# Rotary embedding on VectorE alone, and filler products three to one around the turning of the maxima, in a fused two-attention block

## The edit

Rope moves to VectorE alone: both sine halves and the cosine products are one function (`rope_products`), the sum another (`rope_sum`), and in the cross-attention other work stands between them. GpSimd keeps only the key biases and the reciprocal roots there. The filler products around `turn_maxima` are divided 3 ahead and 1 behind it, where they were 2 and 2; those of keys and values are cut into four steps of 256 columns, and the last step of the first tile goes behind the first pair. In the self-attention `kv_out` stands one half-maximum later, and one `weigh` stands behind the last `divide`.

```diff
@@ gpsimd @@
-                def sines(m):
-                    for t in range(NT):
-                        pool.wait_ge(qk_ok, at(m, 2, t + 1))
-                        turned(nc.gpsimd, t, 0).then_inc(rsin_ok, 1)
                 def cross(b):
                     mean_to_rstd(b + 1, 0)
-                    sines(b + 1)
                     key_biases(b + 1)
@@ tensor @@
-                def gate_up(b, m, bank, parts=(0, 1)):
-                    for part in parts:
-                        for kt in range(NT):
...
+                def gate_up(b, m, bank, steps=range(4)):
+                    for step in steps:
+                        part, kt = divmod(step, NT)
...
-                def keys_and_values(n, tt, kts):
-                    return project(KV_BANKS[tt], 0, tt, srcT, w_min, L, 2 * L, kts)
+                def keys_and_values(n, tt, steps):
+                    for step in steps:
+                        part, kt = divmod(step, NT)
+                        m = project(KV_BANKS[tt], part * L, tt, srcT, w_min, (1 + part) * L, L, (kt,))
+                    return m
@@ tensor, self_attention: fill @@
-                                keys_and_values(n, 0, (0,))
+                                keys_and_values(n, 0, (0, 1))
                         if (where, g) == ("turned", 0) and tail:
-                            keys_and_values(n, 0, (1,)).then_inc(kv_ps, 1)
+                            keys_and_values(n, 0, (2,))
                         if (where, g) == ("first pair", 0) and tail:
                             pe.wait_ge(upd_ok, at(b, 2, 2))
                             turn(FILL, upd, updT_ps)
+                            keys_and_values(n, 0, (3,)).then_inc(kv_ps, 1)
                         if (where, g) == ("second pair", 0) and tail:
                             pe.wait_ge(updT_ok, b + 1)
-                            gate(b, 0, (0, 1))
+                            gate(b, 0, (0, 1, 2))
                         if (where, g) == ("turned", 1) and tail:
-                            gate(b, 0, (2, 3))
+                            gate(b, 0, (3,))
                         if (where, g) == ("second pair", 1) and tail:
-                            gate(b, 1, (0, 1))
+                            gate(b, 1, (0, 1, 2))
                         if (where, g) == ("turned", 2) and tail:
-                            gate(b, 1, (2, 3)).then_inc(gate_ps, 1)
+                            gate(b, 1, (3,)).then_inc(gate_ps, 1)
                         if (where, g) == ("second pair", 2) and tail:
                             pe.wait_ge(z_ok, at(b, 2, 2))
-                            keys_and_values(n, 1, (0,))
+                            keys_and_values(n, 1, (0, 1, 2))
                         if (where, g) == ("turned", 3) and tail:
-                            keys_and_values(n, 1, (1,)).then_inc(kv_ps, 1)
+                            keys_and_values(n, 1, (3,)).then_inc(kv_ps, 1)
@@ tensor, cross_attention: fill (last_fill likewise) @@
                             if g == 0 and ahead:
                                 pe.wait_ge(v_ok, n + 1)
                             pe.wait_ge(hid_ok, at(f, MT, 5 + g))
-                            gate_up(f, 5 + g, GU_BANKS[5 + g], parts=(0,))
+                            gate_up(f, 5 + g, GU_BANKS[5 + g], steps=(0, 1, 2))
                         if where == "turned" and g >= 1 and rest:
-                            gate_up(f, 4 + g, GU_BANKS[4 + g], parts=(1,))
+                            gate_up(f, 4 + g, GU_BANKS[4 + g], steps=(3,))
@@ vector @@
-                def rope(m, tt):
+                def rope_products(m, tt):
                     dve.wait_ge(qk_ok, at(m, 2, tt + 1))
-                    turned(nc.vector, tt, 1)
-                    nc.vector.tensor_tensor(QKc[:, tt, :], QK[:, tt, :], rope_cos[:, tt, :], ALU.mult).then_inc(rcos_ok, 1)
-                    dve.wait_ge(rcos_ok, at(m, 2, tt + 1))
-                    dve.wait_ge(rsin_ok, at(m, 2, tt + 1))
+                    for e in range(2):
+                        turned(nc.vector, tt, e)
+                    nc.vector.tensor_tensor(QKc[:, tt, :], QK[:, tt, :], rope_cos[:, tt, :], ALU.mult).then_inc(rope_ok, 1)
+                def rope_sum(m, tt):
+                    dve.wait_ge(rope_ok, at(m, 2, tt + 1))
                     nc.vector.tensor_tensor(QS[:, tt, :, 0:HD], heads(QKc[:, tt, :]), heads(QKr[:, tt, :]),
                                             ALU.add).then_inc(qp_ok, 1)
@@ vector, self_attention @@
                     update(b)
+                    gain(n + 2)
+                    maxima(n, 0, 1, 0)
                     kv_out(n, 0)
-                    gain(n + 2)
-                    for half in range(2):
-                        maxima(n, 0, 1, half)
+                    maxima(n, 0, 1, 1)
...
                     weigh(n + 1, 5)
-                    weigh(n + 1, 6)
                     clear(0)
                     divide(n, 0, 3)
+                    weigh(n + 1, 6)
@@ vector, cross_attention @@
                     qk_add(n, 0)
+                    rope_products(n, 0)
                     qk_add(n, 1)
-                    rope(n, 0)
                     maxima(b, 1, 1, 0)
+                    rope_sum(n, 0)
                     add_v(n)
                     maxima(b, 1, 1, 1)
-                    rope(n, 1)
+                    rope_products(n, 1)
+                    rope_sum(n, 1)
```

More of the change, by code:

```diff
@@ L810, in build @@
             X1_ok, X1T_ps, X1T_ok = sem2("X1_ok"), sem2("X1T_ps"), sem2("X1T_ok")
-            qkv_ps, qk_ok, v_ok, rsin_ok, rcos_ok, qp_ok = (sem2(n) for n in
-                ("qkv_ps", "qk_ok", "v_ok", "rsin_ok", "rcos_ok", "qp_ok"))
+            qkv_ps, qk_ok, v_ok, rope_ok, qp_ok = (sem2(n) for n in
+                ("qkv_ps", "qk_ok", "v_ok", "rope_ok", "qp_ok"))
             QKT_ps, QKT_ok = sem2("QKT_ps"), sem2("QKT_ok")
@@ L994, in _ @@
                 mean_to_rstd(0, 1)
-                pool.wait_ge(rope_in, 32)
-                sines(0)
                 pool.wait_ge(qp_ok, 2)
@@ L1312, in turn_values @@
                     m.then_inc(Og_ps, 1)
-                def gate_up(b, m, bank, parts=(0, 1)):
-                    for part in parts:
-                        for kt in range(NT):
[L1318 to L1323, removed]
+                def gate_up(b, m, bank, steps=range(4)):
+                    for step in steps:
+                        part, kt = divmod(step, NT)
+                        if m == 0 and step == 0:
+                            pe.wait_ge(X3T_ok, b + 1)
+                        c0 = part * HID + m * P
+                        i_ = nc.tensor.matmul(ps[bank][:, part * C:(part + 1) * C], w_gu[:, kt, c0:c0 + P],
+                                              X3T[:, kt, :], start=(kt == 0), stop=(kt == 1))
+                    if 3 in steps:
                         i_.then_inc(gu_ps, 1)
@@ L1473, in last_fill @@
                             pe.wait_ge(hid_ok, at(f, MT, 6 + g))
-                            gate_up(f, 6 + g, GU_BANKS[6 + g], parts=(0,))
+                            gate_up(f, 6 + g, GU_BANKS[6 + g], steps=(0, 1, 2))
                         if where == "turned" and g in (1, 2):
-                            gate_up(f, 5 + g, GU_BANKS[5 + g], parts=(1,))
+                            gate_up(f, 5 + g, GU_BANKS[5 + g], steps=(3,))
                         if (where, g) == ("turned", 3):
@@ L1522, in _ @@
                 for tt in range(NT):
-                    keys_and_values(0, tt, (0, 1)).then_inc(kv_ps, 1)
+                    keys_and_values(0, tt, range(4)).then_inc(kv_ps, 1)
                 pe.wait_ge(X1_ok, 1)
@@ L1926, in _ @@
                     qk_add(0, tt)
-                    rope(0, tt)
+                    rope_products(0, tt)
+                    rope_sum(0, tt)
                 add_v(0)
```

## The program it belongs to

```python
x = rmsnorm(tokens, attn_norm_w)
scale, shift = split(modulation @ film_w.T + film_b, 2)
x = x * (1 + 0.1 * tanh(scale)) + shift
q, k, v = split(x @ qkv_w.T + qkv_b, 3)
q, k = apply_rope(q), apply_rope(k)   # even*cos - odd*sin, even*sin + odd*cos
tokens = tokens + masked_attn(q, k, v) @ out_w.T + out_b          # self-attention
query, src = rmsnorm(tokens), rmsnorm(seq_tokens)
attended = masked_attn(query @ wq.T + bq, src @ wk.T + bk, src @ wv.T + bv) @ mha_out_w.T + mha_out_b
update = attended * valid_rows                                    # cross-attention
gate = sigmoid(concat(tokens, update) @ gate_w.T + gate_b)
tokens = tokens + gate * update
g, val = split(rmsnorm(tokens) @ gu_w.T + gu_b, 2)
out = tokens + silu(g) * val @ down_w.T + down_b                  # FFN
```

## Where the time went without the edit

| | before |
|---|---|
| time, median of 3 | 1721.77 us |
| profiled execution, its time / its span | 1711.56 / 1709.7 us |
| TensorE (PE) busy | 1570.0 us, 92% |
| VectorE (DVE) busy | 1186.0 us, 69% |
| ScalarE (ACT) busy | 853.8 us, 50% |
| GpSimd (POOL) busy | 307.5 us, 18% |
| chain that ended last | PE 50%, issue 13%, DVE 12%, ACT 8%, POOL 1% |
| granted TensorE clock, mean | 0.981 of full speed |

### Its profile

One profiled execution on the slowest core, in us unless ns is written; L12 is line 12 of the kernel. 1 busy time (PEld: TensorE's weight loads), 2 busy tenths in 40 slices (PEclk: granted clock), 3 DMA queues, 4 the chain that ended last, 5 costly groups with the idle time before them and its releaser, 6 DMA issues.

```text
span 1709.7 us, 33668 instructions
## 1 busy us (share of the span) xinstructions
PE 1570.0 (92%) x11982; PEld 1065.6 (62%) x11982; DVE 1186.0 (69%) x2823; ACT 853.8 (50%) x1596; POOL 307.5 (18%) x492
## 2 busy tenths in 40 slices
PE   6899995778999999999999999999999999999998
PEld 5666662345666666666666666666666666666666
DVE  2599996557767676767676767676767676767653
ACT  4588883334545454545454545454545454545452
POOL 4366662010101010102020202020202020202010
PEclk9999997689999999999999999999999999999999
DMA  6344443011010101010101010101010101010100
GB/s 205 132 172 177 179 172 142 26 34 50 8 59 6 58 7 58 6 58 6 58 6 58 6 58 6 58 6 57 7 54 11 50 14 48 16 47 17 46 13 13
DMA packets 39713, 94.33 MB, mean 55 GB/s; under 512 B 4928, under 2 KB 20704, under 8 KB 39424
## 3 DMA queue, kind: packets, MB, share of 16 engines
q1 hardware_dynamic: 36496, 85.95, 14.4%
q0 software_dynamic: 2176, 7.22, 1.2%
q10 hardware_dynamic: 1008, 0.73, 0.1%
HBM read 56.14 MB, written 37.75 MB: 55 GB/s over the span
## 4 chain that ended last, share of the span: by engine, by line
PE 50%; issue 13%; DVE 12%; ACT 8%; POOL 1%; ACTq 0%; DVEq 0%; POOLq 0%
PE bank L1246 11%; PE bank L1321 10%; PE bank L1226 9%; ACT Pt L1049 6%; PE bank L1332 5%; PE bank L1241 3%; DVE QS L1688 3%; DVE QX L1688 3%; PE bank L1269 3%; PE bank L1301 2%; PE bank L1340 2%; PE bank L1235 1%; PE bank L1219 1%; DVE QKc L1655 1%; PE bank L1310 1%
## 5 line engine op out<-in xcount | busy, mean ns | idle before, releaser
L1049 ACT ACTIVATE Pt<-bank 128x1024 f32<-128x1024 f32 x256 | 262.2, 1024 | 247.4 <-PE bank L1246 247.4
L1246 PE MATMUL bank<-QKT 32*128 32x256 f32 x2048 | 296.5, 407 | 24.3 <-ACT Pt L1049 10.1
L1241 PE MATMUL bank<-QKT 32*128 32x256 f32 x2048 | 275.2, 406 | 2.6 <-ACT QKT L1037 2.6
L1246 PEld LDWEIGHTS bank<-QKT 32*128 32x128 f32 x2048 | 178.2, 187 | 150.8 <-ACT Pt L1049 72.8
L1321 PE MATMUL bank<-X3T,w_gu 128*128 128x256 f32 x1024 | 250.9, 384 | 12.3 <-DVE VP L1664 11.6
L1321 PEld LDWEIGHTS bank<-X3T,w_gu 128*128 128x128 f32 x1024 | 186.1, 191 | 40.6 <-DVE VP L1664 17.2
L1688 DVE TENSOR_REDUCE QS<-bank 128x4 f32<-128x1024 f32 x128 | 155.1, 1222 | 57.7 <-PE bank L1241 57.7
L1688 DVE TENSOR_REDUCE QX<-bank 128x4 f32<-128x1024 f32 x128 | 153.3, 1218 | 40.2 <-PE bank L1241 40.2
L1241 PEld LDWEIGHTS bank<-QKT 32*128 32x128 f32 x2048 | 167.9, 187 | 16.9 <-issue 10.4
L960 POOL TENSOR_TENSOR rstd<-mse,mhalf 128x1 f32<-128x1 f32 x32 | 18.9, 607 | 876.0 <-DVE mse L1751 876.0
L1042 ACT ACTIVATE QKT<-bank 128x256 f32<-128x256 f32 x128 | 49.2, 384 | 245.8 <-PE bank L1269 245.8
(11 more groups left out here) (274 smaller groups left out, 2652.0 us busy)
## 6 DMA issues: line engine op xcount, KB each, us to landing
o<-stored SPq DMA_DIRECT2D x68, 512.0 KB, 3.2
stored<-o SPq DMA_DIRECT2D x64, 512.0 KB, 2.6
src<-in_fside SPq DMA_DIRECT2D x17, 256.0 KB, 2.7
X<-in_x SPq DMA_DIRECT2D x16, 256.0 KB, 6.6
out_dram<-res SPq DMA_DIRECT2D x15, 256.0 KB, 2.2
qrow<-in_cond SPq DMA_DIRECT2D x17, 128.0 KB, 3.3
w_gu<-in_gu_wT POOLq DMA_DIRECT2D x1, 2048.0 KB, 12.3
w_down<-in_down_wT POOLq DMA_DIRECT2D x1, 1024.0 KB, 14.3
```

The costliest lines, as they stand in the source:

```text
L1049: nc.scalar.activation(Pt[:, g % 2, 2 * pair:2 * pair + 2].rearrange("p j t c -> p (j t c)"), psum[:, 4 * 512:6 * 512], ACT.Exp).then_inc( ...
L1241: return nc.tensor.matmul(ps[j][:, qt * C:(qt + 1) * C], QKT[j * HP:(j + 1) * HP, g, qt * P:(qt + 1) * P], QKT[j * HP:(j + 1) * HP, g, C:2 ...
L1246: return nc.tensor.matmul(ps[4 + j % 2][:, kt * C:(kt + 1) * C], QKT[j * HP:(j + 1) * HP, g, C + kt * P:C + (kt + 1) * P], QKT[j * HP:(j + ...
```

## Measured

New time over old: 0.9751, so faster.

| | before | after |
|---|---|---|
| time, median | 1721.8 us (1721.62 to 1724.51) | 1680.66 us (1674.19 to 1682.57) |
| ratio | | 0.9751, 95% interval 0.9723 to 0.9779 |
| profiled execution, its time / its span | 1711.56 / 1709.7 us | 1681.31 / 1679.2 us |
| PE / DVE / ACT / POOL busy, share of span | 92 / 69 / 50 / 18% | 93 / 71 / 51 / 16% |
| one looped pass | 85.85 us | 83.27 us |

What follows compares the result with a forecast made beforehand. TensorE was taken to bound the second layer's loop: 2.3 us of waits removed less 0.5 us for the copy gives 1.8 to 1.9 us a pass, about 28 us over 15 passes: 1694 us, between 1680 and 1712 us 8 times in 10.

Steps and rivals of the forecast that it cites:

- Values 0.8 us earlier: Second layer's loop: VectorE adds the values at least 0.8 us earlier, so the 0.83 us wait goes and 0.8 us come off.
- The wait for the exponents, 0.4 of 0.53 us filled: Self-attention: the key-value step behind the first pair fills 0.4 of the 0.53 us wait for the first exponents.
- The copy that shows with one product behind the turning, 0.5 us a pass: Seven turnings a pass: the copy's end, signal and an uncovered weight load cost 0.07 us each, 0.5 us against the gain.
- the waits for the maxima ahead of the turning: Three products ahead of the turning cover the maxima: waits of 0.38 and 0.31 us go, with some 0.4 us unbracketed.
- some 0.4 us in all of waits too short for a bracket: Part of the maxima term: small waits without a bracket in the profile, some 0.4 us in all, also go.
- The way to the other side, 1740 us: Late copy and late maxima lose 0.5 us at seven turnings: 1.2 us a pass lost, 1740 us; slower overall 0.10.

## Review

### Why the prediction was right in direction and too small in size

**The main cause.** The kernel fell from 1721.8 to 1680.66 us because TensorE hardly waits any more around the turning of the maxima. With two filler products ahead of the turning and two behind it, a group's way through turning, copy, scores, exponents, second pair and maxima took 6.01 us (6.25 in the last group of the cross-attention), longer than TensorE's own work, and TensorE waited 0.3 to 0.5 us ahead of the turning. With three and one the same distance is 5.76 us (5.81). The new division, with rope as before and with the order in VectorE's self-attention that goes with it, gave 1.79 of the 2.58 us a pass (1696.65 us, ratio 0.9834); in this is the key-value product of 0.43 us that now fills the wait for the exponents. The rope part alone gave 0.58 us (1708.12 us, ratio 0.9904).

**What held.** The prediction was 1694 us: a gain of 1.8 to 1.9 us in each of 15 passes, TensorE bound. Direction, mechanisms and the number of passes held. Three of its terms are checked here, the fourth below.

- Values 0.8 us earlier. The products behind them start 0.90 us earlier in the pass. With the rope part alone 0.31 us of this came back as a wait for the maxima and 0.58 us a pass were left; the third product ahead of the turning recovers most of it. The prediction named two reasons, VectorE's cosine product of 1.34 us beside GpSimd and the order of VectorE's work. With half of the sines put back on GpSimd and the new order kept, that product took 1.33 us again and the kernel 1682.6 us: the order alone was needed.
- The wait for the exponents, 0.4 of 0.53 us filled. From the scores behind the turning to the second pair of the first self-attention group are 2.26 us before (1082.26 to 1084.52) and 2.25 us after (1067.59 to 1069.84), with one more product inside, 0.43 us of work.
- The copy that shows with one product behind the turning, 0.5 us a pass. The seven distances from a turning to its scores, 1.22 to 1.24 us before and 0.86 to 0.99 us after, sum to 8.62 and 6.37 us. They fell by 2.25 us although seven products of 0.43 us, 3.0 us, left them. The copy thus costs 0.76 us, 0.11 us a turning where 0.07 was taken. The prediction held the 0.85 us from a turning to the end of its copy to be about as long as a turning and one product; by their starts these are 0.27 and 0.43 us, 0.70 us.

**The step that failed.** It is the size of the waits for the maxima ahead of the turning. The prediction took 0.38 and 0.31 us of them from the brackets, the idle time ahead of a row that the profile prints at the row's end, and "some 0.4 us in all of waits too short for a bracket". This term, 1.1 us, measures 1.9 us. PE's timeline of the kernel before shows how it was missed, at a turning that has no bracket:

```profile
1053.20 1.03 PE L1321 MATMUL bank<-X3T,w_gu 128*128 128x256 f32 x4
1054.37 0.44 PE L1269 MATMUL bank<-eye,QX 128*128 128x128 f32 x2
1054.64 1.03 PE L1321 MATMUL bank<-X3T,w_gu 128*128 128x256 f32 x4
1055.60 0.48 PE L1246 MATMUL bank<-QKT 32*128 32x256 f32 x2
```

By its end the first row leaves 0.14 us of idle time before the turning (1053.20 + 1.03 = 1054.23). But back to back a record, half a product, takes only 0.22 us: 18 of them after the change, from 1057.70 to the next row at 1061.68, are 3.98 us. Four take 0.87 us (1076.95 to 1077.82 after the change), and TensorE could have gone on at 1054.07: it waited 0.30 us. The rest of the row, 0.16 us, holds nothing up: after the change six records from 1039.52 have their printed end at 1040.98, and the turning starts at 1040.81, 1.29 us or 0.215 us a record after them. No wait is left there. Counted so, the five turnings at which before waited cost 0.30, 0.53, 0.48, 0.29 and 0.29 us (a row whose first record takes 0.1 us more, as that at 1085.59, is counted with 0.97 us for four). The Trainium skill, page "Perfetto Trace Analysis", section "Summary: the profiler window per engine type", says that TensorE's window runs to an estimated end; the trace agrees, as its gaps between ends and starts are 0.16 us shorter than those between starts.

The other 0.8 us of waits, less the 0.26 us by which the copy was undervalued, bring 1.85 to about 2.4 us a pass; of the 0.2 us that then lack, 0.1 us is the values, 0.90 us earlier and not 0.8, and 0.1 us the wait at the first turning behind them: 0.17 us before (1047.22 to 1048.36, less 0.97 us for four records) and 0.05 us after (1033.48 to 1034.93, less 1.40 us for six). The range began at 1680 us: the median lies at its edge, and the measured ratio puts the kernel at 1679 us, just outside it. The way to the other side, 1740 us because VectorE, loaded with the whole rope, is late with the maxima, did not come: after the change, at the second half-maximum of the rope stage VectorE waited 0.38 us for TensorE.

The waits of the weight loads, which stand for the same thing without a modelled end of a matmul, show the cause in one view. Engine and line, what was waited for, us in total, times, longest; 170 us of before, then of after:

```profile
PEld bank L1269 <- DVE QS L1688: 4.5, 6, 1.0
...
PEld bank L1269 <- DVE QX L1688: 3.4, 6, 0.8
```

```profile
PEld bank L1259 <- DVE QX L1685: 1.3, 5, 0.3
...
PEld bank L1259 <- DVE QS L1685: 0.6, 2, 0.3
```

The turning's loads waited 7.9 us for VectorE before and 1.9 us after. A load also waits while it has nothing to do ahead of its matmul, so these sums aren't TensorE's loss; their fall shows whose wait it was.

### What to carry to other kernels

Where an engine goes through a ring of hand-overs with filler work between the steps, put the filler where the longest answer is awaited (here the maxima, 1.23 us of VectorE) and leave behind the next step only as much as its shorter answer (a copy of 0.38 us) covers. Both sides can be overdone: three products ahead and one behind gave 5.76 us a group, two and two 6.01, four and none 6.19 (this kernel took 1712.3 us). Count idle time of TensorE from start to start at the rate of a back-to-back run, not from the printed ends: five waits a pass, three of them without a bracket, were 1.9 us, of which the brackets show 0.7. And before an engine is relieved of work, try whether the order alone does it.

### What the runs showed of the hardware

- The first cosine product of a pass (VectorE, both inputs in SBUF, 128x512) took 1.34 us beside GpSimd's sine product and 0.68 us without it. With half of the sines put back on GpSimd, GpSimd's product ran from 1031.02 to 1032.10 and VectorE's from 1031.32 to 1032.65, which is its own 0.68 us and a wait of 0.65 us, nearly to the end of the other. The Trainium skill, page "SBUF — State Buffer", section "Terms", says that VectorE and GpSimd share a port pair that one of them holds for a whole instruction while the other stands; the trace agrees, 0.65 us lost here. GpSimd suffers too: its key-bias copies into QS take 0.67 us before and 0.21 us after the change (medians), since no rope product of VectorE runs beside them any more.
- Such contention can be real and cost nothing. The kernel with 0.65 us of it in each pass takes as long a pass (83.26 us) as the one without (83.27 us), since TensorE was not waiting for that product.
- The granted clock differs between executions of the same kernel: before took 1711.56 us at 0.981 in the profiled one and 1721.89 to 1727.33 us at 0.970 to 0.974 in seven others. That is a quarter of the gain of this change, so differences were read from passes at full clock. In the one trace of before the clock is below its full level mostly between 260 and 380 us, where TensorE was busy 54 to 75% of the time; the seven others have no trace, so where they lost the time is not shown.
